# Decoder layer on one core: masked queries of self-attention computed by GpSimd instead of VectorE

## The edit

GpSimd computes the masked queries: the first two groups of batch 0 at its start, groups 2 and 3 of a batch before the additions of the batch's terms 2 and 4, and the first two groups of the next batch before the addition of term 7. VectorE only copies the turned queries and keys out of PSUM and no longer waits for that copy; a new semaphore tells GpSimd and TensorE of it.

```diff
+        sa_turned_copied = sem("sa_turned_copied")
...
+            def sa_mask_queries(b, g):
+                pool.wait_ge(sa_turned_copied, b + 1)
+                if g >= 2:
+                    pool.wait_ge(sa_scores, GH * (b * SG + g - 1))
+                elif b > 0:
+                    pool.wait_ge(sa_scores, GH * b * SG)
+                for h in range(GH):
+                    nc.gpsimd.tensor_scalar(qm[:, g % 2, h, :], qkT[:, 0, :], hmask[:, g * GH + h:g * GH + h + 1], None,
+                                            ALU.mult).then_inc(sa_qm, 1)
+
             def sa_terms():
+                pool.wait_ge(const_ld, 16 * 7)
+                sa_mask_queries(0, 0)
+                sa_mask_queries(0, 1)
                 for n in range(HID):
                     b, i = divmod(n, 2 * SG)
+                    if i in (2, 4):
+                        sa_mask_queries(b, i // 2 + 1)
+                    elif i == 2 * SG - 1 and b < B - 1:
+                        sa_mask_queries(b + 1, 0)
+                        sa_mask_queries(b + 1, 1)
...
             def sa_head_scores(b, g):
                 for h in range(GH):
 
+                    pe.wait_ge(sa_turned_copied, b + 1)
                     pe.wait_ge(sa_qm, GH * (b * SG + g) + h + 1)
...
-            def sa_mask_queries(g):
-                for h in range(GH):
-                    v.tensor_scalar(qm[:, g % 2, h, :], qkT[:, 0, :], hmask[:, g * GH + h:g * GH + h + 1], None,
-                                    ALU.mult).then_inc(sa_qm, 1)
-
...
                 dve.wait_ge(sa_turned, b + 1)
-                link(v.tensor_copy(qkT, psum[:, 2, :].rearrange("p (a c) -> p a c", a=2)))
-                sa_mask_queries(0)
+                v.tensor_copy(qkT, psum[:, 2, :].rearrange("p (a c) -> p a c", a=2)).then_inc(sa_turned_copied, 1)
                 sa_mask_scores(b, 0)
-                sa_mask_queries(1)
...
                         sa_mask_scores(b, g + 1)
-                        if g < SG - 2:
-                            sa_mask_queries(g + 2)
```

## The computation

```python
B, T, D, H = 4, 256, 128, 16;  DH = D // H          # 16 heads of 8 columns
q, k, v = split(x @ Wqkv.T);  q, k = rope(q), rope(k)
scores = einsum('bhqd,bhkd->bhqk', q, k) / sqrt(DH) # causal
x = layernorm(x + softmax(scores) @ v @ Wo.T)
# beside it, of the first cross-attention layer, the bias of [256, 1601] distances:
hbias = relu(dist[..., None] @ Wth + bth)           # 32 hidden units
qs_bias = (hbias @ Wto + bto)[..., 0]               # summed over the 32
```

## The kernel as it stood

| | |
|---|---|
| median of 3 runs | 3778.02 us |
| profiled execution, its own time | 3781.75 us |
| its span | 3780.0 us |
| PE busy | 3627.7 us, 96% |
| DVE (VectorE) busy | 3248.0 us, 86% |
| ACT (ScalarE) busy | 2829.1 us, 75% |
| POOL (GpSimd) busy | 982.6 us, 26% |

### One profiled run, no edit

One profiled execution on the slowest core, in us unless ns is written; L12 is line 12 of the kernel. 1 busy time (PEld: TensorE's weight loads), 2 busy tenths in 40 slices (PEclk: granted clock), 3 DMA queues, 4 the chain that ended last, 5 costly groups with the idle time before them and its releaser, 6 DMA issues. The chain is left out here.

```text
span 3780.0 us, 80895 instructions
## 1 busy us (share of the span) xinstructions
PE 3627.7 (96%) x32332; PEld 3364.3 (89%) x32332; DVE 3248.0 (86%) x5418; ACT 2829.1 (75%) x4467; POOL 982.6 (26%) x1100
## 2 busy tenths in 40 slices
PE   5889999999999999999999999999999999999977
PEld 4779999999999999999999999999999999999954
DVE  6889889898898899988898899899898998995447
ACT  4667878778787878788787778788788878786521
POOL 1332222222222322322222223223222322220000
PEclk7789999999999999999999999999999999999979
DMA  7888878878787878878787778878787878772000
GB/s 185 167 164 170 152 146 164 154 150 165 151 160 151 160 147 162 154 152 162 150 163 155 151 154 154 156 154 159 155 159 157 154 159 152 138 147 41 10 28 17
DMA packets 236326, 541.67 MB, mean 143 GB/s; under 512 B 27952, under 2 KB 89904, under 8 KB 235952
## 3 DMA queue, kind: packets, MB, share of 16 engines
q0 software_dynamic: 151776, 432.06, 63.5%
q1 hardware_dynamic: 84176, 104.44, 9.2%
HBM read 99.15 MB, written 5.24 MB: 28 GB/s over the span
## 5 line engine op out<-in xcount | busy, mean ns | idle before, releaser
L430 POOL DMA_DIRECT2D sums<-relu x1024 | 906.8, 934 | 2366.8 <-DVE relu L956 1551.9
L839 ACT ACTIVATE probT<-banks 128x512 f32<-128x512 f32 (+1 forms) x2048 | 940.3, 516 | 632.6 <-PE banks L471 632.2
L636 PE MATMUL banks<-ctxT,qk_sb 128*128 128x400 f32 (+1 forms) x6144 | 1250.7, 352 | 4.7 <-DVE nmA L1150 3.8
L636 PEld LDWEIGHTS banks<-ctxT,qk_sb 128*128 128x128 f32 x6144 | 1091.2, 189 | 8.1 <-DVE nmA L1150 5.1
L471 PE MATMUL banks<-ident,prob 128*128 128x128 f32 (+1 forms) x6848 | 958.7, 279 | 21.3 <-ACT product L813 6.4
L951 DVE SCALAR_TENSOR_TENSOR sums<-relu,slope,sums 128x1601 f32<-128x1601 f32 x497 | 932.8, 1877 | 0.0
L1150 DVE CUSTOM_DVE_ANT_0 prob<-banks,sums 128x1200 f32<-128x1200 f32 x512 | 719.4, 1405 | 219.7 <-PE banks L636 132.6
L828 ACT ACTIVATE prob<-prob,nm 128x1601 f32<-128x1601 f32 x512 | 840.2, 1641 | 78.7 <-DVE nm L1150 76.1
L471 PEld LDWEIGHTS banks<-ident,prob 128*128 128x128 f32 (+1 forms) x6848 | 787.9, 142 | 120.7 <-issue 46.5
L785 ACT ACTIVATE relu<-dist,neg_knot 128x1601 f32<-128x1601 f32 x512 | 841.1, 1644 | 44.3 <-DVE sums L951 34.0
L671 PE MATMUL banks<-probT,value 128*64 128x128 f32 (+1 forms) x13312 | 784.0, 275 | 17.2 <-DVE xcur L1107 17.0
(11 more groups left out here) (149 smaller groups left out, 1946.2 us busy)
## 6 DMA issues: line engine op xcount, KB each, us to landing
sums<-relu POOLq DMA_DIRECT2D x512, 400.5 KB, 5.7
sums<-relu POOLq DMA_DIRECT2D x512, 400.0 KB, 4.2
dist<-in_fside SPq DMA_DIRECT2D x16, 1601.0 KB, 9.1
wpair<-products SPq DMA_DIRECT2D x128, 128.0 KB, 2.7
maskb<-in_mask SPq DMA_DIRECT2D x16, 800.5 KB, 5.9
ctxT_in<-in_ctxT SPq DMA_DIRECT2D x16, 800.5 KB, 5.9
wpair<-in_wv SPq DMA_DIRECT2D x128, 64.0 KB, 3.4
wo<-in_wo SPq DMA_DIRECT2D x256, 32.0 KB, 3.0
```

What stands on the lines that cost most here:

```text
L430: nc.gpsimd.dma_start(sums[:, parity, BY_DMA, lo:hi], buf[:, lo:hi], accum_op=ALU.add).then_inc(added[i], 16)
L636: last = mat(psum[:, 3 * c + i, 0:z - a], qk_sb[:, parity, qp, k % 2, (k // 2) * P:(k // 2 + 1) * P].bitcast(F32R), ctxT[:, s % 2, cp, a:z ...
L839: last = fun(probT[0:m, (u - 1) % 2, ts[0]:ts[-1] + 1, :], psum[0:m, 4 + g % 2, 0:len(ts) * P].rearrange("p (t q) -> p t q", q=P), ACT.Copy)
```

## A guess before measuring

Self-attention was taken as bound by its serial chain of accumulating DMAs. Boundaries +5 us, batch 0 about -1.1 and misses +0.5 were summed to +4, about +3.5 after slack at the end: 3781.5 us, between 3774 and 3790.

## On the chip

Run time went up by 1.6%.

| | before | after |
|---|---|---|
| median of 4 runs | 3779.05 us | 3838.72 us |
| range | 3776.23 to 3780.48 | 3836.18 to 3840.61 |
| ratio | | 1.0158, 95% interval 1.0141 to 1.0176 |
| span of the profiled execution | 3780.0 us | 3838.8 us |

What follows compares the result with a forecast made beforehand.

Steps and rivals of the forecast that it cites:

- VectorE's masks cost 18.2 us, the most that could be won: Self-attention, first 240 us: VectorE spends 1.14 us for each four masked queries, 18.2 us in all, the upper limit of gain.
- Inside a batch the saved time turns into waiting: Within self-attention batches: the serial chain of accumulating DMAs limits more than VectorE, so VectorE's saved time mostly becomes waiting.
- The masks before the third and fifth addition need 2 us: Inside a batch on GpSimd: four masks at 0.5 us only just fit the idle 2.04 us; 0.5 us added for misses.
- A mask takes 0.4 to 0.6 us on GpSimd: Mask of 256 columns, estimated from a 512-column memset in 0.525 us; about 0.2 us more than on VectorE.
- At a batch boundary the masks start 3.9 us late: Between batches: masks wait behind GpSimd's addition; next chained addition 1.8 us later; three boundaries, the third milder, +5 us.
- The sum of the terms, 5 and 0.5 less 1.1: Self-attention: boundaries +5 us, misses +0.5, batch 0 gives back about 1.1 where additions wait for VectorE; written as +4.
- The strongest way to the other side: Inside batches: if the DMA chain has slack and VectorE's queue sets the pace, gain 3 to 8 us, near 3772 us.

## Afterwards

### Why the prediction was wrong

The forecast was 3781.5 us (3774 to 3790), 3.5 us over the 3778 then known of before; measured were 3838.72 us against 3779.05. The main cause: GpSimd takes its program in order (in the second batch its masks start at 127.65, right behind the addition issued at 127.06), and the change puts the masks of a batch's third and fourth group behind an addition that waits until the batch's preceding DMA has landed. TensorE's scores wait for the masks, VectorE's minimums for the scores, and the next term of the sum, hence the next addition, stands behind the minimums in VectorE's order. What had been two overlapping chains became one serial loop. The first and third addition of the second batch were 9.4 us apart before and are 18.45 after, the third and fifth 10.7 and 17.6: 16.0 us in this batch and 11.6, 15.0 and 16.9 in the first, third and fourth, which is 59.5 of the 60.0 us that the stage lost. TensorE's wait for masks went from 6.5 us (VectorE's) to 68.2 us (GpSimd's).

The place of the masks was then tried alone and together with their length. Placed ahead of the batch's first addition they took the kernel from 3838.72 to 3802.54 us, 36 us less; made short at that place as well, one instruction of 16 columns a group with the other masked queries left at zero, to 3785.65 us, another 17 less, and 6 us over before. In the other order the short masks give back 6 us and the place 47.

- VectorE's masks cost 18.2 us, the most that could be won. The 18.2 us are right, and nothing of them arrived: VectorE's wait for scores rose by 83 us, from 14.7 to 97.8.
- Inside a batch the saved time turns into waiting, because the chain of DMAs limits. Right for the kernel before. From it the forecast took that the batches would keep their length, and they did not: from the first addition to the end of the seventh, the second batch took 35.8 us before (107.16 to 142.95) and 50.6 after (120.03 to 170.66).
- The masks before the third and fifth addition need 2 us and fit GpSimd's idle 2.04 us; 0.5 us for misses. This is the step that failed: the term of 0.5 us stood for what measured 59.5 us, from the first to the fifth additions of the four batches. It asked how the masks delay the addition behind them, and, other than at the batch boundaries, not how the addition ahead delays the masks. The trace of the kernel before held the answer: in the third batch VectorE made these masks at 155.32 and the scores were taken at 162.40, while GpSimd ends the second addition only at 167.10, a start 11.8 us later. With the same masks placed ahead of the batch's first addition the kernel took 3802.54 us, 36 us less; with the late place kept and the masks cut to one instruction of 16 columns a group, the rest left at zero, 3832.36 us, 6 us less.
- A mask takes 0.4 to 0.6 us on GpSimd. Too low: four take 3.93 us, 0.98 each, and four of which two ran beside VectorE's instructions of 1601 columns 7.10 us. The estimate scaled a memset of 512 columns, which reads nothing. GpSimd's time matters less than the place, and not little: in the kernel before, with VectorE's masks kept and GpSimd executing the same 64 products into a buffer that nobody reads, the time was 3808.83 us, 29 us over before, since the additions behind them go out late.
- At a batch boundary the masks start 3.9 us late; 5 us over three boundaries. Right in mechanism. In the changed kernel the stretches from the fifth addition of a batch to the first of the next grew by 3.0, 1.3 and -0.8 us, 3.5 in all. By itself the late start costs more: with only the first two groups of each batch on GpSimd the kernel took 3788.85 us, 9.5 us over before (interval 6 to 16), and VectorE's wait for the first scores at the second boundary was 7.52 us instead of 1.10; the same stretches grew by 8.4 us in all.
- The sum of the terms, 5 and 0.5 less 1.1, is 4.4 us and was written as 4; that changes nothing here.
- The strongest way to the other side, 3772 us by slack in the DMA chain, did not come. With the masks early and short, VectorE free of its 18 us, the kernel still took 3785.65 us. As this run has the late starts at the boundaries too, it does not tell how much of those 18 us a kernel without them would get.

TensorE also ran at a lower clock. In the changed kernel it was idle for 7.15 us ahead of 129.05, and its granted clock was 0.50 in that gap and 0.50 in the four heads behind it, which is 1.2 of 2.4 GHz, at 1.28 us a head. All eight third and fourth groups of the batches went at 1.16 to 1.42 us a head. In the kernel before only one of them was slow nearly to its end (at 170.83 us, granted clock 0.52), and the others took 0.65 to 0.77 us a head from the second on (granted clock 1.00 from 161.0 to 162.9). Over the stage, 20 to 257 us before and 20 to 317 after, the mean granted clock is 0.76 and 0.68. From the first head to the last these eight groups take 20.4 us before and 31.7 after, so by these rows an estimate of what the clock takes in these products is 11 us, a part of the loop's 59.5. No run holds the clock fixed, so what it costs in the whole stage stays open.

That each kernel loses its time in this stage is seen from the first addition out of `maskb`, the first of the cross-attention loop: it goes out 22.2 us late with the masks ahead of the batch's first addition, 50.5 with short masks at the late place, 8.4 with only the first two groups on GpSimd, 26.8 with the unread products and 5.5 with early and short masks; the medians differ by 23, 53, 9.5, 29 and 6 us.

### What to carry to other kernels

Work moved to an engine that looks idle takes that engine's place in line. Before counting the free time behind it, look at what stands ahead of it and what that waits for; when the wait is for a DMA, and the result feeds the work that starts the next DMA, two chains become one loop. Price an instruction on GpSimd from one that reads as well as writes, and beside the instructions that VectorE will be executing.

### What the runs showed of the hardware

A product of 128x256 f32 with a scalar per partition has a record of 0.915 to 1.267 us on GpSimd in the changed kernel, mean 1.183, where VectorE mostly waited (VectorE: 0.348). The records overlap: back to back one starts every 0.90 us. One of 16 columns takes 0.615 us in the mean and 0.326 at the shortest. By the means that is (1.183 - 0.615) / 240 = 2.4 ns a column, by the shortest (0.915 - 0.326) / 240 = 2.5, and an estimated 0.3 to 0.6 us that do not depend on the columns. The Trainium skill, GPSIMD Engine Reference, section "Elementwise — side-by-side cycle accounting", gives about 2.6 cycles an element for a two-input addition and about 1.8 for a tight loop. At the 1.2 GHz of its section "Specifications", an estimate from the 2.4 ns is 2.8 cycles, slower than both, for one tensor input; here the measurement decides.

Beside VectorE's instructions of 1601 columns the same product took up to 3.727 us (with the unread products) and 5.852 us (with the masks ahead of the batch's first addition), more than a whole VectorE instruction of 1.88 us, and four together 7.10 instead of 3.93 us; VectorE's own 1.11 us instruction beside it took 1.27 us. Beside VectorE's score minimums out of PSUM it took 0.92 us. The Trainium skill, SBUF — State Buffer, section "Who interferes with whom", says that GpSimd shares a pair of ports with VectorE, an exclusive lock, and that VectorE's two-port modes contend for it, and its instructions with two inputs in SBUF where GpSimd's reads SBUF too. The traces agree: the long masks lie beside the 1.88 us multiply-add, which has two SBUF inputs, and the 1.11 us products, and those of 0.92 us beside minimums that take the scores from PSUM. That it is the port and not something else about these instructions was not tried by itself.
